# Attention plus MoE feed-forward on one core: new slots, semaphores and engine orders for the six F tiles done ahead

### Which function is being tuned?

```python
x = x + xattn(layernorm(x), ctx, Wq, bq, Wk, bk)         # x: (4, 512, 512), 2048 tokens of 512
# feed-forward on layernorm(x):
logits = x @ router_w.T; probs = softmax(logits)
top_p, top_i = top_k(probs, 2)                           # 8 experts, 128 places each
keep = pos < CAP                                         # the first 128 of an expert
h = gelu(buf @ w1.T + b1, approximate=False) @ w2.T + b2 # w1: 2048x512, w2: 512x2048, the same for all experts
out[token] += where(keep, h[dest], 0) * prob
```

### Which lines change?

The six early F tiles get semaphores (`ahead_...`) and slot rotations of their own (four for w1, three for w2), and the main loop's step numbers start at 0 instead of 6. The low halves of w2 tiles 3, 4 and 5 move from GpSimd to VectorE. A gelu of one column is put behind ScalarE's last work of the attention stage. The order of the early work is new on ScalarE, VectorE and TensorE: three layer-1 products now come before the first layer-2 product, where two did. The amount of matrix work is the same. The waits of the main loop are renumbered only; the diff is cut to the early part.

```diff
-        w1_slot = lambda s: s if s < W1_SLOTS else s % 2
-        w2_slot = lambda s: s if s < W2_SLOTS else s % 2
+        w1_slot = lambda f: f % W1_SLOTS
+        w2_slot = lambda f: f % W2_SLOTS
+        g_in = lambda u: g[:, u, 0:P]
...
@@ gpsimd
             for r in range(1, TB):
                 gather(r)
-            early_w2(3)
-            early_w2(4)
             for r in range(1, TB):
                 pool.wait_ge(varf_ok, r + 1)
                 power(rsf[:, r:r + 1], vef[:, r:r + 1], rsf_ok)
-            early_w2(5)
@@ scalar
+            act.wait_ge(g4_done, B)
+            act.activation(l_sb[:, 0:1], half_neg[:, 0:1], ACT.Gelu)
...
+            def early_w1(f):
+                act.wait_ge(ahead_l1, f - W1_SLOTS + 1)
+                hi_w1(f, f, w1_slot(f), ahead_w1_hi)
+
+            def early_w2(f):
+                act.wait_ge(ahead_l2, f - W2_SLOTS + 1)
+                hi_w2(f, f, w2_slot(f), ahead_w2_hi)
+
+            def early_gelu(f):
+                act.wait_ge(ahead_l1, f + 1)
+                if f >= 2:
+                    act.wait_ge(ahead_lo, f - 1)
+                act.activation(g_in(f % 2), h_ps[f % 2][:, 0:P], ACT.Gelu, bias=b1c[:, f:f + 1]).then_inc(ahead_gelu, 1)
+
+            def first_w1(s):
+                act.wait_ge(ahead_l1, 5 + s)
+                hi_w1(s, s, s)
+
+            def first_w2():
+                act.wait_ge(ahead_l2, (EARLY - 1) // W2_SLOTS * W2_SLOTS + 1)
+                hi_w2(0, 0, 0)
...
             early_gelu(0)
-            early_w1(4, 0)
+            early_w1(4)
+            early_w1(5)
             early_gelu(1)
-            early_w1(5, 1)
+            early_w2(3)
             early_gelu(2)
-            early_w2(3, 1)
-            early_w2(4, 0)
+            early_w2(4)
             early_gelu(3)
+            first_w1(0)
+            early_w2(5)
+            norm_rows(1)
             early_gelu(4)
-            early_w1(6, 4)
-            norm_rows(1)
-            early_w2(5, 3)
+            early_gelu(5)
+            take_xgT(1)
             norm_rows(2)
-            early_gelu(5)
             norm_rows(3)
-            take_xgT(1)
             take_xgT(2)
             take_xgT(3)
-            step(EARLY - 1, EARLY - 1, 1)
+            first_w2()
+            first_w1(1)
+            act.wait_ge(ahead_lo, EARLY)
+            gelu(0, 0, 0, ranks(0))
@@ vector
             early_g(0)
+            early_w1(4)
+            early_w1(5)
             early_g(1)
-            lo_w1(4, 4, 0)
+            early_w2(3)
             early_g(2)
-            lo_w1(5, 5, 1)
+            early_w2(4)
+            early_g(3)
             stats_rows([1])
-            early_g(3)
+            lo_w1(0, 0, 0)
+            mean_rows([1])
             stats_rows([2])
-            mean_rows([1])
             stats_rows([3])
             mean_rows([2])
+            split_rows(1)
+            mean_rows([3])
+            early_w2(5)
             early_g(4)
-            mean_rows([3])
-            lo_w1(6, hidden(6), 0)
             early_g(5)
-            split_rows(1)
             split_rows(2)
             split_rows(3)
-            step(EARLY - 1, EARLY - 1, 1)
+            lo_w2(0, 0, 0)
+            lo_w1(1, 1, 1)
+            split_g(0, 0, ranks(0))
@@ tensor
-            pe.wait_ge(xg0_lo_ok, 1)
-            layer1_at(0)
-            for s in range(EARLY - 2):
-                layer1_at(s + 1)
-                layer2_at(s)
-
-            layer1_at(EARLY - 1)
+            early_layer1(0)
+            early_layer1(1)
+            early_layer1(2)
+            early_layer2(0)
+            early_layer2(1)
+            early_layer1(3)
+            early_layer1(4)
+            early_layer2(2)
+            early_layer1(5)
             transpose_rows(1)
-            layer2_at(EARLY - 2)
+            early_layer2(3)
             transpose_rows(2)
             transpose_rows(3)
-            layer2_at(EARLY - 1)
-            layer1_at(EARLY)
+            early_layer2(4)
+            early_layer2(5)
+            layer1_at(0)
```

More of the change, by code:

```diff
@@ L176, in build @@
         xg0_raw, xg0_hi, xg0_lo = [t[:, c, :].rearrange("p (a q) -> p a q", q=P) for t, c in ((ctx_raw, 1), (ctx_hi, 0), (ctx_lo, 0))]
-        hidden = lambda s: s if s < EARLY else (s - EARLY) % FT
-        ranks = lambda s: slice(0, P) if s < EARLY else slice(P, BLK) if s < 2 * EARLY else slice(0, BLK)
-        w1_slot = lambda s: s if s < W1_SLOTS else s % 2
-        w2_slot = lambda s: s if s < W2_SLOTS else s % 2
+        hidden = lambda s: s % FT
+        ranks = lambda s: slice(P, BLK) if s < EARLY else slice(0, BLK)
+        w1_slot = lambda f: f % W1_SLOTS
+        w2_slot = lambda f: f % W2_SLOTS
+        PW = P
+        g_in = lambda u: g[:, u, 0:P]
         HEAD = [EARLY + 2] + [2] * (NB - 1)
@@ L233, in build @@
         early_w1_ok, early_w2_ok = sem("early_w1_ok"), sem("early_w2_ok")
+        ahead_l1, ahead_gelu = sem("ahead_l1"), sem("ahead_gelu")
+        ahead_hi, ahead_lo, ahead_l2, ahead_w1_hi, ahead_w2_hi = (sem("ahead_hi"), sem("ahead_lo"), sem("ahead_l2"), sem("ahead_w1_hi"),
+                                                                sem("ahead_w2_hi"))
         w1_hi_ok, w1_lo_ok, w2_hi_ok, w2_lo_ok = sem("w1_hi_ok"), sem("w1_lo_ok"), sem("w2_hi_ok"), sem("w2_lo_ok")
@@ L336, in early_w1 @@
             def early_w1(s):
-                pool.wait_ge(w1_hi_ok, s + 1)
+                pool.wait_ge(ahead_w1_hi, s + 1)
                 pool.tensor_tensor(w1_lo[:, w1_slot(s)], w1_raw[:, :, s * P:(s + 1) * P], f32(w1_hi[:, w1_slot(s)]),
@@ L341, in early_w2 @@
             def early_w2(s):
-                pool.wait_ge(w2_hi_ok, s + 1)
+                pool.wait_ge(ahead_w2_hi, s + 1)
                 pool.tensor_tensor(w2_lo[:, w2_slot(s)], w2_raw[:, s, :], f32(w2_hi[:, w2_slot(s)]),
@@ L454, in take_xgT, with hi_w1, hi_w2 @@
                                row_bank(r)[:, :].rearrange("p (k t) -> p k t", k=HC), ACT.Copy).then_inc(xgT_hi_ok, 1)
-            def hi_w1(s, f, slot):
-                act.activation(w1_hi[:, slot], w1_raw[:, :, bass.ds(f * P, P)], ACT.Copy).then_inc(w1_hi_ok, 1)
-            def hi_w2(s, f, slot):
+            def hi_w1(s, f, slot, done=w1_hi_ok):
+                act.activation(w1_hi[:, slot], w1_raw[:, :, bass.ds(f * P, P)], ACT.Copy).then_inc(done, 1)
+            def hi_w2(s, f, slot, done=w2_hi_ok):
                 act.activation(w2_hi[:, slot], w2_raw[:, bass.ds(f, 1), :].rearrange("p a h -> p (a h)"),
-                               ACT.Copy).then_inc(w2_hi_ok, 1)
+                               ACT.Copy).then_inc(done, 1)
             for b in range(-1, B - 1):
@@ L479, in _ @@
                 for s in AHEAD_W1[nb]:
-                    hi_w1(s, s, w1_slot(s))
+                    hi_w1(s, s, w1_slot(s), ahead_w1_hi)
                 for s in AHEAD_W2[nb]:
-                    hi_w2(s, s, w2_slot(s))
+                    hi_w2(s, s, w2_slot(s), ahead_w2_hi)
                 hi_xT(nb, 0)
@@ L516, in _ @@
             act.wait_ge(b_in, 32)
[L518 to L527, removed]
+            def early_w1(f):
[15 more added lines that the diff above has]
+                hi_w2(0, 0, 0)
             def step(s, f, u_):
                 n1, n2 = (hidden(s + 1), hidden(s + 2)) if isinstance(s, int) else (f + 1, f + 2)
-                if not isinstance(s, int) or s + 2 < EARLY + NB * FT:
+                if not isinstance(s, int) or s + 2 < NB * FT:
                     act.wait_ge(l1_done, s + 1)
                     hi_w1(s + 2, n2, u_)
-                ahead = isinstance(s, int) and s >= EARLY and n1 == 0
-                if ahead and s + 1 < EARLY + NB * FT:
+                ahead = isinstance(s, int) and n1 == 0
+                if ahead and s + 1 < NB * FT:
                     gelu(s + 1, n1, 1 - u_, ranks(s + 1))
-                if not isinstance(s, int) or s + 1 < EARLY + NB * FT:
-                    act.wait_ge(l2_done, s)
+                if not isinstance(s, int) or s + 1 < NB * FT:
+                    if not isinstance(s, int) or s >= 1:
+                        act.wait_ge(l2_done, s)
+                    else:
+                        act.wait_ge(ahead_l2, EARLY)
                     hi_w2(s + 1, n1, 1 - u_)
@@ L547, in _ @@
             early_gelu(0)
-            early_w1(4, 0)
+            early_w1(4)
+            early_w1(5)
             early_gelu(1)
-            early_w1(5, 1)
+            early_w2(3)
             early_gelu(2)
-            early_w2(3, 1)
-            early_w2(4, 0)
+            early_w2(4)
             early_gelu(3)
+            first_w1(0)
+            early_w2(5)
+            norm_rows(1)
             early_gelu(4)
-            early_w1(6, 4)
-            norm_rows(1)
-            early_w2(5, 3)
+            early_gelu(5)
+            take_xgT(1)
             norm_rows(2)
-            early_gelu(5)
             norm_rows(3)
-            take_xgT(1)
             take_xgT(2)
             take_xgT(3)
-            step(EARLY - 1, EARLY - 1, 1)
```

(103 more changed lines are left out.)

### What did one profiled run look like?

One profiled execution on the slowest core, in us unless ns is written; L12 is line 12 of the kernel. 1 busy time (PEld: TensorE's weight loads), 2 busy tenths in 40 slices (PEclk: granted clock), 3 DMA queues, 4 the chain that ended last, 5 costly groups with the idle time before them and its releaser, 6 DMA issues.

```text
span 292.0 us, 4063 instructions
## 1 busy us (share of the span) xinstructions
PE 277.1 (95%) x1356; PEld 221.5 (76%) x1356; DVE 192.9 (66%) x448; ACT 135.5 (46%) x241; POOL 75.0 (26%) x81
## 2 busy tenths in 40 slices
PE   7789999999989988899999999999999999999992
PEld 2557678678667876899888888888888888888871
DVE  3789999899899959767656354376764444444441
ACT  4568738838663057555754432432432432432400
POOL 3334572681630077314600000004200000000023
PEclk9999999999999999999999999999999999999999
DMA  6992958937761230400000000001200000000002
GB/s 217 332 378 95 347 214 270 344 146 256 272 229 70 112 128 8 139 0 6 7 0 0 2 0 0 0 0 53 93 1 0 0 0 0 0 0 0 0 33 113
DMA packets 14592, 28.23 MB, mean 97 GB/s; under 512 B 1320, under 2 KB 2088, under 8 KB 14576
## 3 DMA queue, kind: packets, MB, share of 16 engines
q1 hardware_dynamic: 13120, 24.02, 23.4%
q0 software_dynamic: 1456, 4.00, 4.2%
HBM read 21.59 MB, written 6.43 MB: 96 GB/s over the span
## 4 chain that ended last, share of the span: by engine, by line
PE 77%; DVE 13%; ACT 3%; DMA 3%; issue 1%; POOL 1%; POOLq 0%; SPq 0%; ACTq 0%
PE E L961 12%; PE E L963 11%; PE E L962 11%; PE X L961 8%; PE X L963 7%; PE X L962 7%; PE P L963 5%; PE P L962 5%; PE P L961 5%; DMA ctx_raw<-in_ctxT 3%; PE P L987 1%; DVE attT_lo L660 1%; DVE bn L629 1%; DVE hot L808 1%; ACT xrow L437 1%
## 5 line engine op out<-in xcount | busy, mean ns | idle before, releaser
L512 ACT ACTIVATE att<-E,b1c 128x512 f32<-128x512 f32 (+2 forms) x38 | 23.5, 619 | 58.6 <-PE E L963 58.4
L390 POOL DMA_INDIRECT out<-xrow,id_put x8 | 8.5, 1067 | 135.4 <-DVE xrow L883 134.1
L460 ACT ACTIVATE w_hi<-w_raw 128x512 fp32r<-128x512 f32 (+1 forms) x38 | 23.8, 629 | 36.6 <-PE P L963 36.2
L839 DVE TENSOR_TENSOR w_lo<-w_raw,w_hi 128x512 fp32r<-128x512 f32 x32 | 22.0, 688 | 15.7 <-ACT w_hi L460 15.7
L834 DVE TENSOR_TENSOR w_lo<-w_raw,w_hi 128x512 fp32r<-128x512 f32 x34 | 23.3, 686 | 6.4 <-ACT w_hi L457 6.1
L847 DVE CAST q_hi<-att 128x512 fp32r<-128x512 f32 (+2 forms) x19 | 7.3, 385 | 28.1 <-ACT att L512 28.1
L326 POOL TENSOR_TENSOR xT_lo<-xT_raw,xT_hi 128x512 fp32r<-128x512 f32 x16 | 20.4, 1296 | 18.8 <-ACT xT_hi L411 18.8
L961 PE MATMUL E<-attT_hi,w_hi 128*128 128x512 f32 (+1 forms) x64 | 23.9, 374 | 1.0 <-DVE attT_lo L773 1.0
L961 PE MATMUL E<-xT_hi,w_hi 128*128 128x512 f32 x64 | 24.9, 389 | 0.0
L962 PE MATMUL E<-xT_lo,w_hi 128*128 128x512 f32 x64 | 24.9, 389 | 0.0
L963 PE MATMUL E<-xT_hi,w_lo 128*128 128x512 f32 x64 | 24.9, 389 | 0.0
(11 more groups left out here) (256 smaller groups left out, 710.5 us busy)
## 6 DMA issues: line engine op xcount, KB each, us to landing
xT_raw<-in_xT SPq DMA_DIRECT2D x4, 1024.0 KB, 5.5
xrow<-in_x SPq DMA_DIRECT2D x4, 1024.0 KB, 7.3
w_raw<-in_w1T SPq DMA_DIRECT2D x4, 1024.0 KB, 8.7
w_raw<-in_w2T SPq DMA_DIRECT2D x4, 1024.0 KB, 11.5
out<-xrow SPq DMA_DIRECT2D x16, 256.0 KB, 3.1
ctx_raw<-in_ctxT SPq DMA_DIRECT2D x3, 512.0 KB, 4.0
ctx_raw<-in_ctxT SPq DMA_DIRECT2D x2, 256.0 KB, 3.5
wqk_raw<-in_wqkT SPq DMA_DIRECT2D x1, 256.0 KB, 3.0
```

Of the source, the lines that this page charges most:

```text
L390: pool.indirect_dma_start(out_rows[:, :], bass.IndirectOffsetOnAxis(ap=id_put[:, r:r + 1], axis=0), xg[:, r, :], None, bounds_check=N - 1, ...
L460: act.activation(w2_hi[:, slot], w2_raw[:, bass.ds(f, 1), :].rearrange("p a h -> p (a h)"), ACT.Copy).then_inc(w2_hi_ok, 1)
L512: act.activation(g[:, slot, cols], h_ps[slot][:, cols], ACT.Gelu, bias=b1c[:, bass.ds(f, 1)]).then_inc(gelu_ok, 1)
L839: dve.tensor_tensor(w2_lo[:, slot], w2_raw[:, bass.ds(f, 1), :].rearrange("p a h -> p (a h)"), f32(w2_hi[:, slot]), ALU.subtract).then_inc ...
```

### What were the times without the change?

| | |
|---|---|
| median of 3 runs | 295.41 us (294.91 to 297.11) |
| profiled execution | 293.87 us, span 292.0 us |
| PE (TensorE matmul) busy | 277.1 us, 95% of the span |
| DVE (VectorE) busy | 192.9 us, 66% |
| ACT (ScalarE) busy | 135.5 us, 46% |
| POOL (GpSimd) busy | 75.0 us, 26% |
| granted TensorE clock | 0.999 of full speed |
| chain that ended last | PE 77%, DVE 13%, ACT 3%, DMA 3% |

### Faster or slower?

Change in run time: -0.59%.

The kernel after took 293.34 us (median of 20 runs, 292.7 to 296.08), the kernel before 296.47 us beside it (20 runs). The ratio is 0.9941, 95% interval 0.9915 to 0.9967: 1.0 to 2.5 us, or about 1.7 us, faster.

A forecast was written before the change was run, and what follows sets the result against it. The prediction took TensorE, busy 95% of the span, to bound the kernel. The first 384-column product would start 2.0 us sooner with nothing lost later: 295.4 - 2.0 = 293.4 us; predicted 293.5 us, range 292.0 to 295.2.

The forecast's parts named there:

- the gain could only come from 2.9 us of TensorE's waits in this stretch: First early layer-1 product to first 384-column product: three TensorE waits of 1.07, 0.79 and 1.05 us hold 2.91 us.
- the wait of 1.07 us for the first gelu would vanish: Early tiles: table load moved to idle ScalarE time and a third layer-1 product before the gelu is needed remove 1.07 us.
- GpSimd's subtractions held the row chain: Row chain: beside GpSimd's weight subtractions, k_lo stretches to 1.27 us and the mean to 1.23; normalize waits 0.60 us.
- the row chain would come about 2 us sooner: Gather through split: with the subtractions off GpSimd, at 0.69 us each on VectorE, the chain comes about 2 us sooner.
- VectorE's extra work and TensorE's earlier arrival would leave 2.0 us: End of the stretch: 2.1 us of added subtractions give part back; first 384-column product starts near 115.7 us, 2.0 us gained.
- the in-order waits might line up and cost 2 to 3 us at the last two layer-2 products: ScalarE's late gelus and VectorE's late splits of tiles 4 and 5 idle TensorE 2 to 3 us more; time ends at 296.

### Why was the prediction right?

The forecast was 293.5 us, 2.0 us below the kernel before; measured were 293.34 us and a gain of 1.7 us (1.0 to 2.5). That the two times lie within 0.2 us of each other is in part luck: the stretch from which the 2.0 us were counted gave 1.30 us.

**The main cause.** Two delays came off the way to the first 384-column product: ScalarE's gelu table load of 1.28 us, which stood between the first early product and its gelu, and GpSimd's subtractions of w2 halves, which stretched VectorE's small operations (a subtraction from 0.29 to 1.27 us, a mean from 0.16 to 1.23 us) in the chain that makes rows 128 to 511 ready. With those two parts alone in the old engine orders, the stretch from the first early layer-1 product to the first 384-column product went from 17.65 to 15.91 us, and the kernel to 0.992 (0.9874 to 0.9965) of the time before. The whole change reached 16.35 us and 0.9941. Neither part does it alone: the early load alone gave 17.09 us, the move to VectorE alone 17.07 us, and neither was clearly faster in the timed runs (0.9976, 0.9930 to 1.0022; 0.9975, 0.9929 to 1.0021).

**That the gain could only come from 2.9 us of TensorE's waits in this stretch, and that nothing later would take it back: right.** The count left out a fourth wait, of 0.16 us, in the same stretch. From the first 384-column product to TensorE's last one it is 168.40 us before and 168.38 us after.

**That the wait of 1.07 us for the first gelu would vanish: right.** Third layer-1 product and first layer-2 product now follow without a wait. But that wait was not worth 1.07 us on its own. With the early load alone the stretch got 0.56 us shorter, because VectorE then reaches the first row's statistics 0.68 us before the gathered row has landed, and GpSimd's subtractions stretch what comes next.

**That GpSimd's subtractions held the row chain (gather, statistics, power, mean, normalize, transpose, split): right.** With them on VectorE in the old orders, the way from the first statistics to the 384-column product fell from 9.95 to 8.76 us. With them put back on GpSimd in the new orders, one VectorE cast of 0.23 us took 2.03 us and TensorE waited 2.54 us for the first normalized row. The kernel then took 299.95 us, 1.011 (1.0015 to 1.0205) of the time before, but part of that is a lower granted clock in all four runs (0.972 to 0.984), and in the profiled one 3.15 us were lost ahead of the changed code.

**That the row chain would come about 2 us sooner: too much.** Counted from the first early product, the first row's normalize starts 111.56 - 100.07 = 11.49 us after it before and 110.61 - 100.19 = 10.42 us after it now, 1.07 us sooner; the last row tile's split ends 17.60 us after it before and 16.30 us after it now, 1.30 us sooner. TensorE starts the first 384-column product right behind that split, so this is the whole gain of the stretch.

**That VectorE's extra work and TensorE's earlier arrival would leave 2.0 us: the term of the sum that was mis-sized.** The first 384-column product was put at 115.7 us; it came at 116.54, and the stretch shrank by 1.30 us. The new orders, with their slots and semaphores, cost 0.44 us against the same two parts in the old orders, in one trace of each. What follows on where they come from is read from those two traces and was not tried order by order. In the new orders the first row's statistics stand behind the fourth gelu tile's split and two w2 subtractions, and start 7.94 us after the first early product, not 7.15. And a weight subtraction of VectorE starts at 109.26 us beside GpSimd's first power at 109.31, which then takes 1.07 us instead of 0.56: contention in the other direction, which the prediction does not mention. The new orders give a part back further on (8.41 us from the statistics to the 384-column product, against 8.76).

**That the in-order waits might line up and cost 2 to 3 us at the last two layer-2 products: not in this change.** TensorE goes through both without a wait. Its waits for normalized rows are 1.89 us in all. With the subtractions back on GpSimd, the same orders produced a wait of 2.54 us.

The timed gain (about 1.7 us) is 0.4 us above what the one profiled pair shows (1.30 us in the stretch, 1.1 us of span). The interval holds both, and what makes up the difference, if there is one, was not settled. The granted clock is not what the timed gain rests on: of the timed runs whose mean clock is known and was 0.996 or more, 21 of the kernel before have a median of 295.0 us and 14 of the kernel after one of 293.1 us.

### What carries over to other kernels?

Before you count a wait as gain, find what the engine will wait for next: here a removed wait of 1.07 us was worth 0.56 us alone, because a gather landed 0.68 us after VectorE was ready, and the freed time paid more once useful work was put into it (0.56 + 0.58 us apart, 1.74 us together). When several parts are changed at once, try the cheap ones without the reordering; here two of them in the old orders gave the shorter stretch (15.91 against 16.35 us, one trace each). And when work moves between GpSimd and VectorE, look at which small operations of the critical chain run beside it, on both engines.

### What did the runs show of the hardware?

**VectorE and GpSimd can hold each other up until the other's instruction has ended.** In the kernel before, a 128x128 subtraction of VectorE that starts at 109.17 us ends at 110.44, and GpSimd's subtractions end at 110.30. With the w2 halves back on GpSimd in the new orders, a cast ends at 110.70 + 2.03 = 112.73 us, GpSimd's pair at 112.63: it was held through the rest of one subtraction and the whole of the next. The other way round, GpSimd's power ends 0.43 us after VectorE's 128x512 subtraction in the whole change (110.38 against 109.95) and 0.44 us after it in the second trace without the early table load (113.88 against 113.44). Not every operation is held. In the kernel before, a 128x512 statistics operation of VectorE that starts with GpSimd's subtractions, at 107.77 us, takes its usual 0.69 us. And with both parts in the old orders, GpSimd's one-column power ran from 109.29 to 109.85 us, while VectorE's 128x128 subtraction at 109.39 us took its usual 0.29 us and the 128x512 one at 109.60 us its usual 0.69. The Trainium skill (SBUF — State Buffer, "SBUF: two separate sides") states that the port pair these two engines share is an exclusive lock: a GpSimd operation, or a VectorE operation that has two SBUF inputs or runs in a two-port mode, keeps it for its whole instruction if it started first, and the other blocks. The traces agree with that rule where the first operation was a 128x512 subtraction, on either engine; where it was GpSimd's one-column power, VectorE was not held for the whole instruction, and the measurement stands.

**In three traces the granted clock fell soon after a wait of TensorE, and where the wait was short the fall cost more than the wait.** In the two traces of the whole change without the early table load, TensorE waited 0.57 us and went on; 0.5 us later in one, 1.5 us later in the other, its clock went from 2.4 to 1.2 GHz. In one it stayed there for 3.4 us (1.70 us lost, three times the wait), in the other for 17 us. With the w2 halves back on GpSimd it fell 1 us after a wait of 2.54 us and stayed low for 7 us; in the same trace it had fallen once before, 1.5 us after a wait of 2.68 us. In the traces of the kernel before and of the whole change it stayed at 1.00 throughout this stretch, though there too are waits, of 1.07 and 0.89 us. So a wait is now and then followed by a loss of several microseconds, which a count of waits leaves out. With the table load put back, the whole change showed no gain over the kernel before (1.0014, 0.9972 to 1.0057): 296.31 us against 293.34 with the load early, though the load by itself accounts for 0.57 us. The median of its runs' mean granted clocks was 0.993, against 0.997; by estimate that is 0.004 of 294 us, or 1.2 us. In its profiled execution the stretch also began 1.24 us later than in the whole change's (101.43 against 100.19 us), for a longer wait for `ctx_lo` ahead of the changed code (2.05 against 0.98 us). So what the clock costs in the timed runs is not settled, and what decides whether it falls was not tried on its own.
